# Where TensorE writes the exponents of a unit, and two dense products near the end of the attention

## The diff under test

The function `exponents(u)` is cut into `source_rows(u)`, with the wait for the exponential of the unit before, and `target_rows(u)`. The source rows of unit `v + 2` are placed in slot `v`, behind the products of unit `v + 1`, save for the first unit of a pair, whose source rows stay at the head of the slot with the three dense products that were there before. The target rows are written at the head of the slot. In slot 14, `hold_clock` puts two products of 128x512 whose result nobody reads between the heads of unit 13 and the products of unit 15.

```diff
-        WARM_UP, WARM_GATES, HOLD = 4, 3, 3
+        WARM_UP, WARM_GATES, HOLD, HOLD_LAST = 4, 3, 3, 2
...
-            def exponents(u):
+            def source_rows(u):
...
                 if u:
                     pe.wait_ge(exp_done, u)
-                if bb == 0 and q == 0 and i:
+                if u % 4 == 0 and i:
                     for _ in range(HOLD):
                         nc.tensor.matmul(up_bank(0), sel[:, 0, :], selflat[:, 0:PTOK], start=True, stop=True)
                 pe.wait_ge(split_G, i + 1)
...
+
+            def target_rows(u):
+                b, q = divmod(u, 2)
+                i, bb = divmod(b, 2)
                 pe.wait_ge(split_ready, i + 1)
                 for j in range(UHEADS):
...
+            def hold_clock():
+
+                pe.wait_ge(gflat_ready, 1)
+                for _ in range(HOLD_LAST):
+                    nc.tensor.matmul(pS[:, :], sel[:, 0, :], selflat[:, 0:PTOK], start=True, stop=True)
...
-            exponents(0)
+            source_rows(0)
+            target_rows(0)
             turn_queries(1)
-            exponents(1)
+            source_rows(1)
+            target_rows(1)
...
             for v in range(SLOTS):
                 i, r = divmod(v, 4)
                 if 1 <= v and v + 1 < UNITS:
-                    exponents(v + 1)
+                    if (v + 1) % 4 == 0:
+                        source_rows(v + 1)
+                    target_rows(v + 1)
...
                 if 1 <= v <= UNITS:
                     heads(v - 1)
+                if v == UNITS - 2:
+                    hold_clock()
                 if 1 <= v and v + 1 < UNITS:
                     products(v + 1)
+                if v + 2 < UNITS and (v + 2) % 4:
+                    source_rows(v + 2)
                 if r == 3 and i + 1 < PAIRS:
                     turn_rows(i + 1)
```

## The program it belongs to

```python
log_fg_mat = log_f_cum[:, :, :, None] - log_f_cum[:, :, None, :]
log_D = jnp.where(ltr, log_fg_mat + ig[:, :, None, :], -jnp.inf)
max_log_D = jnp.max(log_D, axis=-1, keepdims=True)
D = jnp.exp(log_D - max_log_D)
qk = jnp.einsum('bhsd,bhtd->bhst', qh, kh) / jnp.sqrt(jnp.float32(dh))
C = qk * D
normalizer = jnp.maximum(jnp.abs(jnp.sum(C, axis=-1, keepdims=True)), jnp.exp(-max_log_D))
h = jnp.einsum('bhst,bhtd->bhsd', C / (normalizer + EPS_BACKEND), vh)
...
x = x + _L0_xattn_ref(_layernorm(x, axis=-1), ctx_1024, ctx_1024, ...)
x = x + _L0_ffn_ref(_layernorm(x, axis=-1), ...)
```

## Baseline

| | |
|---|---|
| time, median of 3 runs | 162.04 us (160.87 to 164.13) |
| profiled execution | 161.06 us, its span 159.0 us |
| TensorE (PE) busy | 144.8 us, 91% of the span |
| VectorE (DVE) busy | 108.8 us, 68% |
| ScalarE (ACT) busy | 107.0 us, 67% |
| GpSimd (POOL) busy | 99.1 us, 62% |
| mean granted clock of TensorE | 0.976 |

### Its profile

How to read it: one execution, slowest core, us unless ns; L and a number is a source line. 1 busy time by engine, 2 the same in 40 slices (tenths; PEclk the granted TensorE clock), 3 DMA queues, 4 the chain that set the end, 5 groups by cost and what they waited for, 6 DMA issues and landing times.

```text
span 159.0 us, 3601 instructions
## 1 busy us (share of the span) xinstructions
PE 144.8 (91%) x1214; PEld 101.9 (64%) x1214; DVE 108.8 (68%) x335; ACT 107.0 (67%) x224; POOL 99.1 (62%) x103
## 2 busy tenths in 40 slices
PE   6669789999999999899997998999988999999991
PEld 2234577677776777678775565547665788887741
DVE  2379288988989989797996689582476436554601
ACT  3155728496685978886559474379997969768701
POOL 8715732222470738739888689638957798987900
PEclk9999999999999999996998699999999999999998
DMA  5977991000000000000004980399000992899202
GB/s 144 295 207 244 320 260 31 4 0 2 4 0 0 4 0 4 0 6 0 0 14 119 225 190 0 97 227 213 1 0 13 233 238 66 211 222 229 70 0 66
DMA packets 13234, 15.74 MB, mean 99 GB/s; under 512 B 1488, under 2 KB 7648, under 8 KB 13216
## 3 DMA queue, kind: packets, MB, share of 16 engines
q1 hardware_dynamic: 12976, 14.95, 38.0%
q10 hardware_dynamic: 240, 0.57, 1.3%
HBM read 14.33 MB, written 1.18 MB: 98 GB/s over the span
## 4 chain that ended last, share of the span: by engine, by line
PE 44%; DVE 17%; ACT 12%; POOL 11%; issue 8%; DMA 4%; ACTq 1%; DVEq 0%; POOLq 0%
PE pQK L910 5%; DMA spread<-consts 4%; POOL hrstd L497 4%; ACT x2hat L668 3%; PE pE L887 2%; PE pT L1055 2%; ACT sel L724 2%; PE pE L1024 2%; PE pT L1057 2%; DVE Mrow L1183 2%; POOL D L467 2%; PE pT L1056 2%; PE pH L947 2%; PE pH L951 2%; PE pE L1026 2%
## 5 line engine op out<-in xcount | busy, mean ns | idle before, releaser
L467 POOL TENSOR_SCALAR_AFFINE_SELECT D<-D 128x1024 f32<-128x1024 f32 x16 | 18.0, 1122 | 27.3 <-ACT D L637 27.3
L1225 DVE TENSOR_TENSOR C<-pQK,D 128x1024 f32<-128x1024 f32 x16 | 19.5, 1216 | 6.7 <-POOL D L467 3.8
L637 ACT ACTIVATE D<-pE 128x1024 f32<-128x1024 f32 x16 | 16.3, 1019 | 6.4 <-PE pE L891 6.2
L910 PE MATMUL pQK<-qT,keys 32*128 32x128 f32 x256 | 18.6, 282 | 1.6 <-DVE C L1225 1.3
L724 ACT ACTIVATE sel<-spares 128x512 fp32r<-128x512 f32 x27 | 16.9, 625 | 3.4 <-PE pH L1057 1.4
L910 PEld LDWEIGHTS pQK<-qT,keys 32*128 32x128 f32 x256 | 15.6, 186 | 5.2 <-issue 5.2
L524 POOL TENSOR_TENSOR Mst<-spares,sel 128x512 fp32r<-128x512 f32 x9 | 11.7, 1295 | 4.9 <-ACT sel L724 4.9
L1370 DVE TENSOR_TENSOR spares<-pQK,laid 128x512 f32<-128x512 f32 x12 | 8.1, 685 | 7.7 <-ACT pQK L714 7.7
L714 ACT ACTIVATE pQK<-pE 128x512 f32<-128x512 f32 x21 | 12.3, 583 | 1.1 <-DVE spares L1370 1.1
L887 PE MATMUL pE<-sel,Gst 128*128 128x256 f32 x64 | 11.9, 309 | 1.0 <-ACT D L637 0.5
L524 POOL TENSOR_TENSOR sel<-spares,sel 128x512 fp32r<-128x512 f32 x9 | 11.6, 1293 | 0.9 <-ACT sel L724 0.8
(11 more groups left out here) (205 smaller groups left out, 379.9 us busy)
## 6 DMA issues: line engine op xcount, KB each, us to landing
laid<-gate_rows_hbm SPq DMA_DIRECT2D x12, 256.0 KB, 6.1
keys<-gate_rows_hbm SPq DMA_DIRECT2D x8, 256.0 KB, 5.1
x_sb<-x SPq DMA_DIRECT2D x4, 256.0 KB, 5.1
ctxT<-ctx_cols SPq DMA_DIRECT2D x4, 256.0 KB, 4.8
ctx_sb<-ctx_rows SPq DMA_DIRECT2D x4, 256.0 KB, 5.4
keys<-ctx_cols SPq DMA_DIRECT2D x32, 32.0 KB, 3.8
ctxT<-gate_rows_hbm SPq DMA_DIRECT2D x4, 256.0 KB, 4.6
D<-gate_rows_hbm SPq DMA_DIRECT2D x4, 256.0 KB, 4.6
```

Of the source, the lines that this page charges most:

```text
L467: nc.gpsimd.affine_select(out=d, in_=d, pattern=[[0, UHEADS * TILES], [1, P]], compare_op=ALU.is_ge, fill=0.0, base=0, channel_multiplier= ...
L637: nc.scalar.activation(D[:, u % 2, :, :, :].rearrange("p h k s -> p (h k s)"), pE[:, :, :, :].rearrange("p h k s -> p (h k s)"), ACT.Exp). ...
L910: last = nc.tensor.matmul(pQK[:, 2 * group + e, k, :], keys[rows, e, a + k * P:a + (k + 1) * P], qT[rows, i % 2, t:t + P], start=True, sto ...
L1225: nc.vector.tensor_tensor(C[:, u % 2, :, :, :].rearrange(flat), pQK[:, :, :, :].rearrange(flat), D[:, u % 2, :, :, :].rearrange(flat), ALU ...
```

## Expected

TensorE, almost gapless in program order up to 92 us, was taken to set the end: +1.0 +1.0 -0.85 = about +1.1 us on the profiled 161.06, or less on the median 162.04, giving 162.6 us, between 159.8 and 164.8.

## Timing with the edit

Slower: a run takes 2.5% more time than it did.

The changed kernel took 166.19 us in the median (164.85 to 172.26, 4 executions), against 163.08 us for the kernel before in the same comparison (160.87 to 164.65, 4 executions). The ratio is 1.025, 95% interval 1.0187 to 1.0313: slower, by about 3 us in the medians; the interval leaves open whether it is by more than 2%. The executions of every kernel here spread over several us, and stretches at a low TensorE clock come in some of them and not in others; the ratios leave out executions over 1.5% above a kernel's fastest, so I also give medians over all of them. The two profiled executions are 161.06 us (span 159.0) and 166.01 us (span 164.0).

A forecast was written before the change was run, and what follows sets the result against it.

The forecast's parts named there:

- Only slots 3, 7, 11 and 13 change their order: TensorE up to 92 us: only there do source rows pass the turned rows or gate transposes; no separate size.
- Slot 13 was put at no cost: Slot 13: source rows pass the gate's transposes, which have slack; cost 0.
- Slots 3 and 7 cost 0.5 us each: Source rows push turned rows back up to 0.67 us, 0.5 us reaching the state products; +1.0 us for both slots.
- In slot 11 TensorE stands about 1.0 us for the exponential of unit 12: Slot 11: TensorE, ready at 70.87 us, idles until ScalarE's exponential, begun at 70.91, ends; +1.0 us.
- The low-clock stretch behind it stays as it was: The dip at 72.5 to 76.2 us, at 0.55, stays; its going would be worth 1.7 us.
- The two dense products keep the clock up ahead of the experts: At 86.1 to 90.0 us, clock 0.56 before: worth 1.7 us, at half a chance, so -0.85 us.
- the 2.0 us forecast for them: Order and waits: +1.0 us for slots 3 and 7 and +1.0 us for the idle time in slot 11.

The follow-up runs named there:

- the wait alone: Kernel before, order kept, plus a TensorE wait in slot 11 for the exponential of unit 12 ahead of the turned rows; median 163.97 us, ratio 1.0173.
- the move without its wait: Kernel with only the slot-11 move, with ScalarE's exponential of unit 12 brought forward; median 164.24 us, ratio 1.0077 to the kernel before.

## Review

### Why the prediction was wrong

The forecast was 162.6 us in the median, a slowdown of about 1.1 us on the traced 161.06 us, in a range of 159.8 to 164.8 us. Measured were 166.19 us in the median against 163.08 us for the kernel before.

The main cause is the move in slot 11: the source rows of unit 13 placed ahead of the turned rows and the logits. With this move alone the kernel took 167.27 us in the median (161.40 to 170.28) against 162.98 us, 4.3 us more; with it taken back, and everything else of the change kept, 162.06 us, 4.1 us less than the changed kernel. About 1.0 us of this is the wait that the move makes, and some 3 us are time at the lower clock.

Five steps of the forecast can be judged.

- Only slots 3, 7, 11 and 13 change their order: right. Elsewhere the source rows stood right behind the products before as well. Slot 13 was put at no cost and had none: between the products of units 14 and 15 the changed kernel lost nothing.
- Slots 3 and 7 cost 0.5 us each because the turned rows, and with them `vw` and the state's products, come later: right in mechanism, a little small. The state's products waited 0.49 and 0.55 us, and the products behind them began 0.67 and 0.64 us later. With the slot-11 move taken back and the rest kept, executions at full clock took 161.49 to 162.07 us against 160.37 us for the kernel before.
- In slot 11 TensorE stands about 1.0 us for the exponential of unit 12: right, 1.02 us. With this move alone the one execution at full clock took 161.40 us against 160.37 us for the kernel before.
- The low-clock stretch behind it stays as it was, 3.7 us long: this step failed, and it is the one behind the main cause. The stretch grew to 10.5 us. From the products of unit 12 to those of unit 14 TensorE needed 14.59 us, against 10.53 us in an execution with the same order and the same wait at full clock: 4.06 us for the low clock. Before it was 10.24 us, against 9.69 us in a kernel with the old order there at full clock: 0.55 us. So the low clock brings 4.06 - 0.55 = 3.51 us of the 5.0 us between the two traces, and order and wait at full clock 10.53 - 9.69 = 0.84 us. The forecast saw the new idle microsecond as a reason for the stretch to stay and put no price on its growing.
- The two dense products keep the clock up ahead of the experts, worth 1.7 us, with half a chance: the clock was up there (1.00 against 0.56), but the gain did not reach the end. The first expert product began 1.33 us nearer to the last unit's products, and the second then waited 0.63 us for the router's differences, which hang on the head norm through VectorE and ScalarE; at chunk 3 the gain was 0.26 us. With the dense products alone, 1.48 us shrank to 0.40 us in the same way, and the median was 162.88 us against 162.98 us. The forecast counted what the clock is worth to TensorE alone; it was worth little in a stretch where another chain ended close behind TensorE. Three traces without the dense products (the move alone, the wait alone, and the move without its wait) were at full clock there too, so that they are what keeps it up is not shown.

The 3.51 us hold for the two traces, of which the one before, 161.06 us, is near its kernel's fastest. The medians part otherwise, since the kernel before loses time to a low clock too: its median of 162.98 us stands 2.6 us above its 160.37 us at full clock. The changed kernel had no execution at full clock; with its wait filled it had two, of 162.79 and 162.84 us, and its median stands 3.4 us above them. So of the 3.1 us between the medians some 2.4 us are order and waits, 0.4 us more than the 2.0 us forecast for them, and the rest, 0.7 us, is clock. That it is no more has a reason that the forecast did not have either: with slots 3, 7 and 13 and the dense products changed, but not slot 11, six of ten executions stayed at full clock, and the median was 0.9 us below the kernel before although the order costs 1.1 to 1.7 us. Which of these edits does it was not tried. The move in slot 11 undid that.

Which half of the slot-11 move brings the low clock down for long is not settled. In single traces each half had a longer low stretch than the 3.7 us of before: 6.7 us with the wait alone, order kept, and 13.7 us with the order alone, the exponential done sooner. In the medians neither half lost much to the clock. The wait alone stood 1.0 us above before (163.97 us), no more than the wait itself. The order alone stood 1.6 us above before (164.24 us), of which 0.9 to 1.3 us were there at full clock as well (the exponential done sooner also shifts ScalarE's work); but four of its ten executions were above the slowest of before, one of them at 170.50 us. Together they cost 4.3 us, some 3 us more than the wait. The order puts the logits, eight products of only 16 columns, between the source rows and the target rows, so that four dense products follow them instead of eight. That this is how the order acts is argued from the timeline and was not tried by itself. Filling the wait with four dense products brought the changed kernel from 166.19 to 163.30 us, which fits, but that filler may have made up for the order as well as for the wait.

The Trainium skill, "TensorE: Matmul & The Clock Gate", section "What's actually happening", says that the gate goes by how busy the array has been, and that the moments at which it judges are not tied to the start of the kernel. The traces agree with the second: with the same instructions up to slot 14, one execution had the products of unit 1 at 1.92 us and another at 1.16 us. In its section "Why this matters for your kernels" the same page lays drops in the middle of a kernel to long idle gaps between bursts. Here the measurement differs and decides: the clock fell at 73.10 us after 2.30 us without any idle time, and stayed low for 13.7 us in which the engine was always busy.

### What to carry to other kernels

Where stretches at the lower clock come and go between executions, ask of a reordering of TensorE how it may lengthen them, and not only what waits it makes. Look at the mean granted clock of several executions: one trace, here of 161.40 us for the kernel with the slot-11 move alone and a median of 167.27 us, can hide the whole effect. Compare executions at full clock first; they give the price of the order and the waits. What remains in the medians is the clock, and the kernel before has its share of it too. Before a wait on another engine is put ahead of independent work, look whether that engine is ready in every slot where the rule applies: here three of the four slots were harmless or cheap (0.7 us at most in the traces), and the fourth, slot 11, cost more than all others.

### What the hardware showed that I had not expected

- A busy TensorE can stay at the lower clock for a long time: 10.50 us busy of 10.50 us at 0.51, and 13.70 of 13.70 us at 0.51.
- How often an execution stays at full clock seems to go with the code, as far as so few executions tell. At full clock throughout were 1 of 14 and 2 of 13 executions of the kernel before, 6 of 10 with slots 3, 7 and 13 moved and the dense products added, none of the changed kernel's four, and two of four with its wait filled.
- Products with 32 rows and 128 columns, sixteen of them, take 1.16 us at full clock and 2.08 us at the lower one, 1.8 times as much; but the 3.9 us at 0.56 ahead of the experts cost only 0.3 to 0.4 us by chunk 3.
